# The fourth row's layer norm behind the second sum, the second matrix inside the first quad, and VectorE splits the down weights

## The chip, the cores and the metric

One NeuronCore of one Trainium2 chip runs the whole program. The metric is the time of one execution on the device in microseconds, the median of several runs. Engines: PE is TensorE, DVE is VectorE, ACT is ScalarE, POOL is GpSimd, SP is SyncE, which issues the DMAs.

## The reference, cut to what matters

Four residual layers follow one another on x of shape (2, 2048, 512). Ids choose weights for each of the two batch rows.

```python
x = x + x @ W0[cat] + b0[cat]                                     # L0
x = x + (x @ A[lang].T) @ B[lang].T + emb[lang]                    # L1, rank 16
# L2: expert and shared gated feed-forward, 512 -> 2048 -> 512, mixed by a softmax of token 0
e = (gelu(x @ wi0) * (x @ wi1)) @ wo
s = (gelu(x @ sWi0) * (x @ sWi1)) @ sWo
w = softmax(relu(concat(e[:, 0], s[:, 0]) @ g0) @ g1)
x = x + e * w[0] + s * w[1]
# L3: causal moving average, gate, two modulated traces, two gates, Wout, layer norm over the 512 features
ctx = ema(x, tau_ctx); gated = x * sigmoid([x, ctx] @ Wg + bg)
mod = 0.5 + sigmoid(gelu(x @ Wn1 + bn1) @ Wn2 + bn2)
temporal = sum_d blend[d] * ema(gated * mod[d], tau[d])
out = (gelu(x @ Wsoma + bsoma) * sigmoid(temporal @ Wtemp + btemp)) @ Wout
x = x + (out - mean) / sqrt(var + 1e-5) * gamma + beta
```

## The kernel before, in words

The 4096 positions are worked in four blocks of 1024 (`blk`), each in two halves of 512 columns (`h`). Features lie on the partitions, in four tiles of 128 (`KT`). Every product is made of three matmuls of 128x512 (`three`): each operand is split into a high part (rounded, made by ACT) and a low part (value minus high part, made by DVE or POOL).

**Category product.** L0 and L1 are folded into one 512x512 matrix M per batch row: W0 plus identity, plus a low-rank correction. For row 0 that is made at the start; for row 1 it is made while block 0's second half runs through the category product (`turned`, `codes`, `corrections` on PE, `code_lo`, `matrix_parts`, `bias_column` on DVE, `matrix_hi` on ACT), and SP stores its two parts to DRAM (`pre_hi`, `pre_lo`) ahead of the feed-forward's loads. `category(h, blk)` multiplies a half of x by M; ACT takes the four tiles out of PSUM (`z_tiles`).

**Feed-forward.** 2048 hidden units are worked in 8 pairs of tiles for the expert and 8 for the shared weights: 16 quads `q`. A quad has two passes, s = 0 for Wi0 and s = 1 for Wi1; a pass makes four products of tiles and halves by seven smaller ones (a Strassen-Winograd scheme). For that, the second half's values are combined with the first's (`combos` on DVE: sums T1 to T4, each with a high part by ACT's `combo_part` and a low part by DVE), and the weights are combined by POOL (`combine`), split by ACT (`up_hi`) and POOL (`up_rest`). DVE adds the seven products up (`sums`), ACT applies gelu, DVE multiplies (`gated_up`), ACT and POOL split the result (`high`, `low`), and PE multiplies by the down weights (`down`), whose parts are made by ACT (`down_hi`) and by POOL (`down_rest`, lines 469 to 474). DVE adds each result to an accumulator (`emptied`) and the sum for token 0 (`token0`). PE's order in a quad is pass 0, down of the quad before for half 0, pass 1, down for half 1.

**Rest of a block.** Soma, gate, context, temporal and out products follow. `out_rows(h)` leaves 4 rows of 128 positions in four PSUM banks; `layer_norm(h, i)` on DVE norms one: statistics, aggregate, add of eps, scale by gamma, then, after POOL's inverse root (`inverse_std`), a multiply-add with the residual. For h = 1 the residual is the transposed z2 (`z2_rows`), which ACT copies out of PSUM (`row_copy`), since the same banks take the out product.

**What sets the order.** Each engine runs its own list, written by hand; semaphores join them. Blocks overlap: the category product of block blk + 1 and its `combos` run between the out products of block blk. Then come four norms of half 1 (line 1682), and then the next block's first `sums`. Blocks 1 and 2 are one loop in the program, blocks 0 and 3 stand outside it.

The places the change touches: SP lines 323 to 326, 348 to 415; POOL 469 to 546; PE 608 to 640, 708 to 711, 790 to 828; ACT 881 to 894, 938 to 1020, 1120 to 1138, 1169 to 1200; DVE 1236 to 1249, 1317 to 1320, 1359 to 1408, 1451 to 1500, 1593 to 1613, 1663 to 1685. The order of DVE at the first block's entry is this:

```python
            z_rest(0)
            code_lo(1)
            matrix_parts(1)
            bias_column(1)
            combos(0)
```

Of the kernel before, what the change touches and what calls it, by code (L numbers as in the profile page):

```python
# [38 lines left out]
KT = D // P  # L39
# [26 lines left out]
def build(nc, t, out):  # L66
    ctx = ExitStack()
    with ctx:
# [146 lines left out]
        m_parts = ((w_hi[2], w_lo[2]), (w_hi[1], w_lo[1]))  # L215
        b_raw = (gate_acc[0:6 * RANK, :], units[0:6 * RANK, 0, :])
# [31 lines left out]
        def _(sp):  # L248
# [74 lines left out]
            for row in range(BATCH):  # L323
                sp.wait_ge(m_lo_ready, (row + 1) * KT)
                for pre, w in zip((pre_hi, pre_lo), m_parts[row]):
                    sp.dma_start(pre[PRE + row, :, :, :], w[:, :, :].bitcast(F32)).then_inc(cat_stored[row], ONE_DMA)
# [6 lines left out]
            def body(blk, nxt):  # L333
# [73 lines left out]
                for h in range(HV):  # L407
# [3 lines left out]
                    for i in range(TT):  # L411
                        sp.wait_ge(ids_loaded, IDS)
# [14 lines left out]
        def _(pool):  # L427
# [41 lines left out]
            def down_rest(blk, q, side):  # L469

                pool.wait_ge(down_hi_ready, blk * NQ + q + 1)
                for f in range(2):
                    ins = pool.tensor_tensor(w_lo[2][:, 2 * side + f, :], raw[2][:, f, :], w_hi[2][:, 2 * side + f, :].bitcast(F32), ALU.subtract)
                ins.then_inc(down_split, 1)

# [23 lines left out]
            def body(blk, nxt):  # L499

                def quad(q, side):
# [5 lines left out]
                    else:  # L507
                        down_rest(blk, q, side)
# [5 lines left out]
                    if first:  # L514
                        down_rest(blk, q, side)
                    else:
# [9 lines left out]
                up_rest(1, blk, 0)  # L526
                quad(0, 0)
# [17 lines left out]
                for i in range(TT):  # L545
# [9 lines left out]
        def _(pe):  # L555
# [12 lines left out]
            def category(h, blk, bank_waits, tiles=range(KT)):  # L568
# [3 lines left out]
                for m in tiles:  # L572
# [3 lines left out]
                    for k in range(KT):  # L576
                        if h == 0 and m == 0 and first:
                            pe.wait_ge(m_lo_ready, k + 1)
                        mm = three(ps[:, Z_BANK + m, :], weight(2, k, m), (c_hi[:, k, :], c_lo[:, k, :]) if h and not first else zed(k, h),
# [28 lines left out]
            def corrections(row):  # L608

                pe.wait_ge(code_ready, row + 1)  # L610
                for i in range(KT):
                    if row and i == KT - 1:
                        pe.wait_ge(m_ready, row * KT + 1)
                    pe.matmul(ps[:, M_BANK[row][i], :], p_hi[0:6 * RANK, row, i * P:(i + 1) * P], b_w[row],
                              start=True, stop=True).then_inc(m_done, 1)
                pe.wait_ge(t_ready, row + 1)
# [7 lines left out]
            corrections(0)  # L624
            category(0, 0, lambda m: pe.wait_ge(m_ready, m + 1))
# [1113 lines left out]
```

## Time and profile before

| | us |
|---|---|
| median of 3 runs (lowest, highest) | 2564.8 (2564.41, 2566.57) |
| the profiled execution | 2563.82 |
| its span, first to last instruction | 2562.0 |
| PE busy | 2517.6 |
| DVE busy | 1667.4 |
| POOL busy | 1552.6 |
| ACT busy | 978.1 |

The mean granted clock of TensorE was 0.998. Busy times overlap, so they don't add up to the span; what counts is where PE idles and what ends each wait.

### The profile page before, as it was taken

The numbers are of one execution on the slowest core, as the hardware profiler recorded it, in microseconds if no ns is written. First come the engines' busy times: TensorE is split into PE (matmuls) and PEld (weight loads), VectorE is DVE, ScalarE is ACT, GpSimd is POOL, SyncE is SP. The second block draws the span as 40 slices with busy tenths as digits, with TensorE's granted clock in tenths as the row PEclk, the third lists the DMA queues.
The fourth block names the chain that finished last, engine by engine and source line by source line (L and its number), as shares of the span: only waits on it lengthen the run. The fifth ranks groups of instructions, "written<-read, shape, count | busy, mean of one in ns | idle before, by whom it ended". The sixth has DMA issues, their size and how long they took to land. (4 is left out here: it accounts for less than half of the span.)

```text
span 2562.0 us, 33888 instructions
## 1 busy us (share of the span) xinstructions
PE 2517.6 (98%) x11184; PEld 2076.4 (81%) x11184; DVE 1667.4 (65%) x2533; ACT 978.1 (38%) x1320; POOL 1552.6 (61%) x1481
## 2 busy tenths in 40 slices
PE   6999999999999999999999999999999999999998
PEld 4788888888878888888878888888887888888886
DVE  6656665667866555567776555666877666555577
ACT  4433333334533333324453333332444333333242
POOL 3988887710297777761049777775106877777400
PEclk9999999999999999999999999999999999999999
DMA  5232332223111111221412111213221211121220
GB/s 180 91 107 98 111 110 67 73 107 132 50 67 50 50 57 50 73 93 72 148 37 72 51 56 57 66 49 115 91 99 58 67 49 49 50 73 50 102 87 34
DMA packets 66652, 198.36 MB, mean 77 GB/s; under 512 B 8118, under 2 KB 8630, under 8 KB 60150
## 3 DMA queue, kind: packets, MB, share of 16 engines
q1 hardware_dynamic: 66550, 197.12, 22.1%
q8 instruction: 50, 0.82, 0.1%
q14 instruction: 52, 0.43, 0.1%
HBM read 174.03 MB, written 23.07 MB: 77 GB/s over the span
## 5 line engine op out<-in xcount | busy, mean ns | idle before, releaser
L479 POOL TENSOR_TENSOR p_lo<-units,p_hi 128x512 fp32r<-128x512 f32 x256 | 382.6, 1515 | 320.9 <-ACT p_hi L1004 320.9
L1384 DVE TENSOR_TENSOR act<-ps,act 128x512 f32<-128x512 f32 x576 | 390.0, 686 | 145.5 <-PE ps L560 129.1
L1004 ACT ACTIVATE p_hi<-units 128x512 fp32r<-128x512 f32 x256 | 160.4, 628 | 642.5 <-DVE units L1390 462.9
L558 PE MATMUL ps<-p_hi,w_lo_c 128*128 128x512 f32 x1024 | 399.6, 390 | 0.0
L559 PE MATMUL ps<-p_lo,w_hi_c 128*128 128x512 f32 x1024 | 398.4, 389 | 0.0
L560 PE MATMUL ps<-p_hi,w_hi_c 128*128 128x512 f32 x1024 | 398.4, 389 | 0.0
L465 POOL TENSOR_TENSOR w_lo_a<-raw_a,w_hi_a 128x512 fp32r<-128x512 f32 (+1 forms) x256 | 299.8, 1203 | 158.3 <-ACT w_hi_a L900 158.0
L1417 DVE TENSOR_TENSOR acc<-ps,acc 128x512 f32<-128x512 f32 x480 | 310.5, 686 | 41.2 <-PE ps L560 40.6
L558 PE MATMUL ps<-z_hi,w_lo_a 128*128 128x512 f32 x768 | 300.5, 391 | 10.3 <-DVE wide L1611 3.1
L465 POOL TENSOR_TENSOR w_lo_b<-raw_b,w_hi_b 128x512 fp32r<-128x512 f32 (+1 forms) x256 | 289.7, 1164 | 18.6 <-ACT w_hi_b L900 18.6
L560 PE MATMUL ps<-z_hi,w_hi_a 128*128 128x512 f32 x768 | 298.9, 389 | 0.0
L559 PE MATMUL ps<-z_lo,w_hi_a 128*128 128x512 f32 x768 | 298.9, 389 | 0.0
L491 POOL TENSOR_TENSOR rstd<-mean_var,neg_half 128x1 f32<-128x1 f32 x32 | 17.7, 552 | 449.2 <-DVE mean_var L1603 449.2
L558 PE MATMUL ps<-z_hi,w_lo_b 128*128 128x512 f32 x640 | 249.1, 389 | 0.0
L560 PE MATMUL ps<-z_hi,w_hi_b 128*128 128x512 f32 x640 | 249.0, 389 | 0.0
L559 PE MATMUL ps<-z_lo,w_hi_b 128*128 128x512 f32 x640 | 249.0, 389 | 0.0
L1390 DVE TENSOR_TENSOR units<-act,units 128x512 f32<-128x512 f32 x256 | 215.3, 841 | 24.4
L560 PEld LDWEIGHTS ps<-p_hi,w_hi_c 128*128 128x128 f32 x1024 | 192.2, 188 | 40.0
L558 PEld LDWEIGHTS ps<-p_hi,w_lo_c 128*128 128x128 f32 x1024 | 192.2, 188 | 39.7
L559 PEld LDWEIGHTS ps<-p_lo,w_hi_c 128*128 128x128 f32 x1024 | 192.2, 188 | 39.6
L1384 DVE TENSOR_TENSOR units<-ps,act 128x512 f32<-128x512 f32 x192 | 132.1, 691 | 141.6 <-PE ps L560 103.4
L558 PEld LDWEIGHTS ps<-z_hi,w_lo_a 128*128 128x128 f32 x768 | 144.1, 188 | 45.9 <-issue 4.4
(243 smaller groups left out, 4937.7 us busy)
## 6 DMA issues: line engine op xcount, KB each, us to landing
raw_a<-Wi_in SPq DMA_DIRECT2D x64, 512.0 KB, 3.3
raw_b<-Wi_in SPq DMA_DIRECT2D x64, 512.0 KB, 3.3
raw_c<-Wo_in SPq DMA_DIRECT2D x64, 512.0 KB, 3.6
wide<-g_in SPq DMA_DIRECT2D x8, 1024.0 KB, 5.7
w_hi_a<-pre_hi SPq DMA_DIRECT2D x8, 1024.0 KB, 4.9
w_lo_a<-pre_lo SPq DMA_DIRECT2D x8, 1024.0 KB, 7.0
w_hi_b<-pre_hi SPq DMA_DIRECT2D x8, 1024.0 KB, 4.8
w_lo_b<-pre_lo SPq DMA_DIRECT2D x8, 1024.0 KB, 7.0
```

The costliest lines, as they stand in the source:

```text
L465: ins = pool.tensor_tensor(flat(w_lo[s])[:, cols], raw[s][:, at, :].rearrange("p s n -> p (s n)"), flat(w_hi[s])[:, cols].bitcast(F32), AL ...
L479: pool.tensor_tensor(p_lo[:, i, :], units[:, i, :], p_hi[:, i, :].bitcast(F32), ALU.subtract).then_inc(p_lo_ready, 1)
L491: pool.tensor_tensor(rstd[:, i % 2, :], mean_var[:, i % 2, 1:2], neg_half[:, :], ALU.pow).then_inc(rstd_ready, 1)
L558: pe.matmul(dst, w[1], v[0], start=first, stop=False)
L559: pe.matmul(dst, w[0], v[1], start=False, stop=False)
L560: return pe.matmul(dst, w[0], v[0], start=False, stop=last)
L1004: act.activation(p_hi[:, tile_at, :], units[:, tile_at, :], ACT.Copy).then_inc(p_hi_ready, 1)
L1384: dve.tensor_tensor(dst, ps[:, bank, :], other, ALU.add).then_inc(sum_ready, 1)
L1390: dve.tensor_tensor(units[:, i, :], value, units[:, i, :], ALU.mult).then_inc(p_ready, 1)
L1417: dve.tensor_tensor(dst, ps[:, O_BANK + m, :], src, ALU.add).then_inc(acc_done, 1)
```

## The change

1. `down_rest` moves from POOL's list to DVE's: in each quad it stands behind the sums of pass 0.
2. The matrix of batch row 1 is finished inside the first quad of block 0. PE runs `category(1, 0)` through, then the codes; three corrections and the bias stand between the first and the second product of pass 0, the fourth behind the pass. DVE's `code_lo(1)` stands inside `combos(0)`, the matrix tiles ahead of and behind the first `sums`. ACT's `code_hi(1)` stands inside `late_combos`, its matrix parts inside quad 0. The parts lie in `wide` and `acc` instead of `w_hi[1]` and `w_lo[1]`; SP stores them behind quad 1's loads and waits for the stores.
3. In `late_combos` ACT's first row copy stands at the head, the third z tile is not followed by T4 any more, and the order of the rest shifts by one.
4. At a boundary DVE norms three rows behind `combos`; the fourth row's norm goes into the next block's first `sums`: its scaled part behind the second sum, its result behind the seventh. POOL's inverse root for it stands behind `up_rest(1, blk, 0)`. ACT's `copy_first(1, 0)` waits for that result and stands ahead of `up_hi(0, blk, 1)`. The norms' scratch is `act2[2 + i % 2]`.
5. SP issues the second pass's load of quad 1 for the next block ahead of the store of the fourth row.
6. In the last block ACT copies half 0's z2 rows out of PSUM too, `temporal(1)` waits for these copies and no longer for the norms, and DVE's norms 2 and 3 of half 0 stand between the soma gates.

The diff, cut to its core:

```diff
-        m_parts = ((w_hi[2], w_lo[2]), (w_hi[1], w_lo[1]))
-        b_raw = (gate_acc[0:6 * RANK, :], units[0:6 * RANK, 0, :])
+        m_parts = ((w_hi[2][:, :, :], w_lo[2][:, :, :]), (wide[:, KT:2 * KT, :].bitcast(F32R), half(acc[:, 0], 1).bitcast(F32R)))
+        b_raw = (gate_acc[0:6 * RANK, :], act2[0:6 * RANK, 3, :])
...
@@ SP @@
                         loads(q, *((mine, 0) if q < QF else (shared, QF)))
+                        if q == 1:
+                            store_matrix(1)
+                            sp.wait_ge(cat_stored[1], 2 * ONE_DMA)
...
-                    sp.wait_ge(up_split, passes + 2)
-                    up_weight(1, mine, 1)
...
                     for i in range(TT):
+                        if nxt and h and i == TT - 1:
+                            sp.wait_ge(up_split, passes + PASSES + 2)
+                            up_weight(1, bass.ds(expert1, 1), 1)
...
@@ POOL @@
                     if first:
                         combine(1, blk, q + 1)
-                    else:
-                        down_rest(blk, q, side)
...
-                    if first:
-                        down_rest(blk, q, side)
-                    else:
+                    if not first:
                         combine(1, blk, q + 1)
...
                 up_rest(1, blk, 0)
+                if not (isinstance(blk, int) and blk == 0):
+                    inverse_std(blk * (HV * TT) - 1, TT - 1)
                 quad(0, 0)
...
-                for i in range(TT):
+                for i in range(TT - 1 if nxt else TT):
                     inverse_std(blk * (HV * TT) + TT + i, i)
...
@@ PE @@
-            category(1, 0, lambda m: pe.wait_ge(z_ready, m + 1), range(2))
+            category(1, 0, lambda m: pe.wait_ge(z_ready, m + 1))
             codes(1)
-            category(1, 0, lambda m: pe.wait_ge(z_ready, m + 1), range(2, 3))
-            corrections(1)
-            category(1, 0, lambda m: pe.wait_ge(z_ready, m + 1), range(3, KT))
-            pe.wait_ge(m_ready, BATCH * KT)
-            pe.wait_ge(c_ready, BATCH)
...
                 product(X0, s, A11, lambda k: zed(k, 0))
+                between()
...
+                def second_row():
+                    if zero:
+                        corrections(1, range(3))
+                        bias_correction(1)
...
-                up(0, blk, 0, first=True)
+                up(0, blk, 0, first=True, between=second_row)
+                if zero:
+                    corrections(1, range(3, KT))
                 up(1, blk, 0)
...
-                        if h:
+                        if h and nxt:
                             pe.wait_ge(result_ready, blk * (HV * TT) + (m + 1))
+                        elif h:
+                            pe.wait_ge(z2_copied, blk * TT + (m + 1))
...
@@ ACT @@
-            def late_combos(blk, copy=lambda i: None):
-                copy(0)
-                for j, k in ((T2, 0), (T3, 0), (T3, 1)):
+            def late_combos(blk, copy=lambda i: None, code=lambda: None):
+                copy(0)
+                combo_part(T4, 0, blk)
+                z_part(2, blk)
+                for j, k in ((T2, 0), (T3, 0)):
                     combo_part(j, k, blk)
                 copy(1)
-                for j, k in ((T2, 1), (T4, 1)):
+                code()
+                for j, k in ((T3, 1), (T2, 1), (T4, 1)):
                     combo_part(j, k, blk)
...
                         if s:
                             act.wait_ge(p_ready, (blk * NQ + q) * 4)
+                            if start:
+                                act.wait_ge(result_ready, blk * (HV * TT))
...
                     down_hi(blk, q, side, down_free)
+                    if start and zero:
+                        matrix_hi(1, range(3))
...
+                    if start and zero:
+                        matrix_hi(1, range(3, KT))
+                    if start:
+                        copy_first(1, q)
                     if not tail:
                         up_hi(0, blk, q + 1, pass_done(2 * q))
-                    copy_first(1, q)
+                    if not start:
+                        copy_first(1, q)
...
                     if h and m < 2:
-                        act.wait_ge(result_ready, blk * (HV * TT) + (TT - 1 + m))
+                        act.wait_ge(u_ready, per_tile + KT)
...
+                if not nxt:
+                    for i in range(TT):
+                        row_copy(i, 0)
...
                     early_combos(blk + 1)
-                    z_tiles(1, blk + 1, range(2, 3), u_waits=per_tile + KT)
-                    mid_combos(blk + 1)
-                    z_tiles(1, blk + 1, range(3, KT), u_waits=per_tile + KT)
+                    z_tiles(1, blk + 1, range(2, KT), u_waits=per_tile + KT)
                     late_combos(blk + 1, row_copy)
...
@@ DVE @@
-                low((T2, 0), (T3, 0), (T3, 1), (T2, 1), (T4, 1))
+                low((T2, 0), (T3, 0))
+                code()
+                low((T3, 1), (T2, 1), (T4, 1))
                 z_low(3)
-                for i in range(TT):
+                for i in range(TT - 1):
                     norm(i)
...
                     add(u3, X[2], u2, 3, 1)
+                    if row:
+                        norm_scaled(blk * (HV * TT), 1, TT - 1)
...
                     add((units[:, 1, :], u2)[s], X[2], u2, 7, 4)
+                    if row:
+                        dve.wait_ge(z2_copied, blk * TT)
+                        norm_result(blk * (HV * TT), TT - 1, wide[:, CTX_IN + TT - 1, :])
...
+                def down_rest(q, side):
+
+                    dve.wait_ge(down_hi_ready, blk * NQ + q + 1)
+                    for f in range(2):
+                        ins = dve.tensor_tensor(w_lo[2][:, 2 * side + f, :], raw[2][:, f, :], w_hi[2][:, 2 * side + f, :].bitcast(F32), ALU.subtract)
+                    ins.then_inc(down_split, 1)
...
                     sums(0, q)
+                    down_rest(q, side)
...
+                    if isinstance(blk, int) and blk == 0:
+                        for i in range(3):
+                            matrix_tile(1, i)
+                        bias_column(1)
+                        sums(0, 0)
+                        down_rest(0, 0)
+                        matrix_tile(1, 3)
+                        for i in range(KT):
+                            matrix_rest(1, i)
+                        sums(1, 0)
+                    else:
+                        sums(0, 0, row=True)
+                        down_rest(0, 0)
+                        sums(1, 0)
...
-                    for i in range(TT):
-                        layer_norm(0, i)
+                    layer_norm(0, 0)
+                    layer_norm(0, 1)
                 soma_gate(1, 0)
-                for m in range(1, KT):
+                if not nxt:
+                    layer_norm(0, 2)
+                soma_gate(1, 1)
+                u_rest(1, 0)
+                if not nxt:
+                    layer_norm(0, 3)
+                for m in range(2, KT):
```

`norm_scaled` and `norm_result` are the two halves of the old `layer_norm`: statistics to scale by gamma, and the final multiply-add. `matrix_tile(row, i)` and `matrix_rest(row, i)` are the two steps of the old `matrix_parts`, and `bias_correction` is the second half of the old `corrections`.

## Rows read from the trace of the kernel before

**Rows 1.** The page, part 1: busy us of each engine, share, instructions.
```profile
PE 2517.6 (98%) x11184; PEld 2076.4 (81%) x11184; DVE 1667.4 (65%) x2533; ACT 978.1 (38%) x1320; POOL 1552.6 (61%) x1481
```

**Rows 2.** Waits of PE: engine, line, releaser; total, times, longest.
```profile
PE ps L558 <- issue: 4.8, 3, 1.6
...
PE ps L558 <- DVE wide L1611: 3.1, 1, 3.1
...
PE ps L558 <- DVE act L1384: 2.3, 2, 1.7
...
PE ps L558 <- POOL w_lo_a L465: 1.4, 1, 1.4
```

**Rows 3.** Instructions by line, 200 to 500 us; count, busy, mean ns, idle before.
```profile
L473 POOL TENSOR_TENSOR w_lo_c<-raw_c,w_hi_c 128x512 fp32r<-128x512 f32 x20 | 25.5, 1297 | 0.0
...
L1427 DVE TENSOR_TENSOR gate_in<-ps,gate_in 128x4 f32<-128x4 f32 x9 | 1.5, 162 | 39.6 <-PE ps L560 39.6
```

**Rows 4.** Timeline of PE at the entry: start, length, instruction, idle before.
```profile
42.97 0.39 PE L601 MATMUL ps<-w_hi_b,p_lo 128*128 128x512 f32 x1
...
65.30 0.79 PE L558 MATMUL ps<-c_hi,w_lo_a 128*128 128x512 f32 x1 [8.06 <-DVE c_lo L1293]
```

**Rows 5.** Timeline of DVE at the entry.
```profile
40.42 2.29 DVE L1260 TENSOR_TENSOR z_lo<-acc,z_hi 128x2048 fp32r<-128x2048 f32 x1 [0.78 <-ACT z_hi L866]
...
56.67 0.74 DVE L1278 SCALAR_TENSOR_TENSOR units<-ps,c_col,acc 128x512 f32<-128x512 f32 x1
...
64.56 0.68 DVE L1293 TENSOR_TENSOR c_lo<-acc,c_hi 128x512 fp32r<-128x512 f32 x1
...
78.71 1.42 DVE L1384 TENSOR_TENSOR act<-ps,act 128x512 f32<-128x512 f32 x2 [2.77 <-ACT act L969]
```

**Rows 6.** Timeline of DVE at the first boundary, beside POOL's splitting.
```profile
673.57 2.90 DVE L1293 TENSOR_TENSOR z_lo<-units,z_hi 128x512 fp32r<-128x512 f32 x2
```

**Rows 7.** Stretches: length, busy time of PE to POOL, clock, DMA, GB/s.
```profile
65.30:68.40 3.10, 3.10 (x7) 2.48 (x8) 2.31 (x3) 3.02 (x4) 2.71 (x2) 0.51 0.00 0
...
2531.00:2534.00 3.00, 3.00 (x13) 2.46 (x14) 2.76 (x6) 0.00 (x0) 0.56 (x1) 1.00 0.23 87
```

**Rows 8.** Timeline of POOL at the entry and the first boundary.
```profile
78.28 4.94 POOL L465 TENSOR_TENSOR w_lo_a<-raw_a,w_hi_a 128x512 fp32r<-128x512 f32 x4 [1.30 <-ACT w_hi_a L900]
...
707.21 5.37 POOL L465 TENSOR_TENSOR w_lo_a<-raw_a,w_hi_a 128x512 fp32r<-128x512 f32 x4
```

**Rows 9.** The page, part 6: DMA issues, count, size, us to landing.
```profile
pre_lo<-w_lo_b SPq DMA_DIRECT2D x1, 1024.0 KB, 7.0
```

**Rows 10.** Timeline of ACT at the first boundary.
```profile
680.17 0.59 ACT L1138 ACTIVATE wide<-ps 128x512 f32<-128x512 f32 x1
```

**Rows 11.** Timeline of PE at the first boundary.
```profile
677.36 1.91 PE L810 MATMUL ps<-ident,acc 128*128 128x128 f32 x16
...
680.86 0.47 PE L558 MATMUL ps<-w_hi_b,p_lo 128*128 128x512 f32 x1 [1.58 <-issue]
...
712.72 0.49 PE L558 MATMUL ps<-z_hi,w_lo_a 128*128 128x512 f32 x1 [1.65 <-DVE act L1384]
```

**Rows 12.** Timeline of DVE at the first two boundaries.
```profile
693.83 0.69 DVE L1598 BATCH_NORM_STATS2 stat<-ps 128x6 f32<-128x512 f32 x1
...
695.74 1.68 DVE L1611 SCALAR_TENSOR_TENSOR wide<-act,rstd,wide 128x512 f32<-128x512 f32 x1
...
705.80 2.32 DVE L1384 TENSOR_TENSOR act<-ps,act 128x512 f32<-128x512 f32 x3 [3.53 <-ACT act L969]
...
1327.10 0.69 DVE L1384 TENSOR_TENSOR act<-ps,units 128x512 f32<-128x512 f32 x1 [1.61 <-issue]
```

**Rows 13.** Timeline of DVE in the last block.
```profile
2528.27 0.69 DVE L1598 BATCH_NORM_STATS2 stat<-ps 128x6 f32<-128x512 f32 x1
...
2538.64 0.69 DVE L1586 SCALAR_TENSOR_TENSOR acc<-act,acc 128x512 f32<-128x512 f32 x1
...
2543.11 0.69 DVE L1586 SCALAR_TENSOR_TENSOR acc<-act,acc 128x512 f32<-128x512 f32 x1 [1.06 <-ACT act L1128]
```

More of the change, by code:

```diff
@@ L578, in category @@
                             pe.wait_ge(m_lo_ready, k + 1)
-                        mm = three(ps[:, Z_BANK + m, :], weight(2, k, m), (c_hi[:, k, :], c_lo[:, k, :]) if h and not first else zed(k, h),
+                        mm = three(ps[:, Z_BANK + m, :], weight(2, k, m), (c_hi[:, k, :], c_lo[:, k, :]) if h else zed(k, h),
                                    first=(k == 0), last=(k == KT - 1))
@@ L606, in codes, with corrections @@
                 mm.then_inc(t_done, 1)
-            def corrections(row):
+            def corrections(row, tiles=range(KT)):
                 pe.wait_ge(code_ready, row + 1)
-                for i in range(KT):
+                for i in tiles:
                     if row and i == KT - 1:
@@ L646, in product, with up @@
                 mm.then_inc(up_done, 1)
-            def up(s, blk, q, first=False):
+            def up(s, blk, q, first=False, between=lambda: None):
                 n = blk * PASSES + 2 * q + s
@@ L850, in x_hi @@
                 act.wait_ge(x_loaded[h], blk * ONE_DMA + ONE_DMA)
-                act.activation(c_hi[:, :, :] if h and not (isinstance(blk, int) and blk == 0) else half(z_hi, h), xs(h), ACT.Copy).then_inc(x_hi_ready, 1)
+                act.activation(c_hi[:, :, :] if h else half(z_hi, h), xs(h), ACT.Copy).then_inc(x_hi_ready, 1)
             def z_tiles(h, blk, tiles=range(KT), u_waits=None):
@@ L915, in code_hi, with matrix_hi @@
                 act.activation(p_hi[0:6 * RANK, row, :], ps[0:6 * RANK, CODE_BANK[row], :], ACT.Copy).then_inc(code_hi_ready, 1)
-            def matrix_hi(row):
+            def matrix_hi(row, tiles=range(KT)):
                 dst = m_parts[row][0]
                 act.wait_ge(code_done, row + 1)
-                for i in range(KT):
+                for i in tiles:
                     act.wait_ge(m_ready, row * KT + i + 1)
@@ L1264, in x_lo, with combos @@
                 dve.wait_ge(x_hi_ready, blk * HV + h + 1)
-                hi, lo = (c_hi[:, :, :], c_lo[:, :, :]) if h and not (isinstance(blk, int) and blk == 0) else (half(z_hi, h), half(z_lo, h))
+                hi, lo = (c_hi[:, :, :], c_lo[:, :, :]) if h else (half(z_hi, h), half(z_lo, h))
                 dve.tensor_tensor(lo, xs(h), hi.bitcast(F32), ALU.subtract).then_inc(x_lo_ready, 1)
-            def combos(blk, norm=lambda i: None):
+            def combos(blk, norm=lambda i: None, code=lambda: None):
                 def z(m, h):
@@ L1458, in quad @@
                     sums(1, q)
+                    if first and ffn == 0 and isinstance(blk, int) and blk == 0:
+                        dve.wait_ge(cat_stored[1], 2 * ONE_DMA)
                     for m in range(2):
```

134 lines of the change are left out of this document (67 added, 67 removed).

## The prediction

> **What bounds the kernel now.** I read the page first: TensorE (PE) is busy 2517.6 of 2562.0 us [rows 1], so a change that takes no matmul away can win at most the 44.4 us in which PE idles. Then the waits of PE, longest first. Behind the load of the first weights at the very start, which the change leaves alone, stands one of 8.06 us at the entry of the first feed-forward, behind a low part that VectorE (DVE) makes [rows 4]. Three follow of 1.6 us each (4.8 in all, put down to "issue"), one at each of the three boundaries between blocks; 3.1 us behind a layer norm in the last block; 2.3 us behind DVE sums and 1.4 us behind GpSimd's (POOL's) low part of up weights, at the boundaries too [rows 2]. Last I read the steady feed-forward, 200 to 500 us, by lines [rows 3]: PE has no wait there, DVE waits 39.6 us in nine rows (4.4 us a quad) between the sums of the first pass and the token-0 sum, and POOL spends 25.5 us on twenty instructions for the low part of the down weights, 2.55 us a quad. So the quads decide nothing as they are; entry, boundaries and tail do.
>
> **The low part of the down weights moves from POOL to DVE.** 64 quads, two instructions each. On DVE a 128x512 subtraction takes 0.68 to 0.69 us beside an idle POOL [rows 5]; two beside a working POOL took 2.90 us [rows 6]. So 1.3 to 2.9 us a quad, at a place where DVE waits 4.4 us [rows 3] and where the high part has long been made. I take 1.4 us, hidden: nothing on the path. It would show only where the pair grows past 4.4 us. The row of 2.90 us says that the two engines hinder each other, by 0.76 us an instruction. The Trainium skill (SBUF — State Buffer, "SBUF: two separate sides") speaks against this move: a VectorE instruction with two SBUF inputs and a GpSimd instruction that reads SBUF take one port pair in turn, and the later one blocks wholly. By that rule a new subtraction may wait out a whole POOL instruction, and the time would come out as rival C has it; the rows bear it out in kind, not in that size. POOL gets 2.55 us a quad back, which matters only in the first two quads of a block.
>
> **Entry (block 0).** Before, the combinations of the second half begin behind the second row's matrix work; the eighth low part, which the second product waits for, ends at 64.56 + 0.68 = 65.24 and PE goes on at 65.30 [rows 4, 5]. After, the combinations follow the split that ends at 40.42 + 2.29 = 42.71 [rows 5], and the category product runs through: two of four tiles end at 42.97 [rows 4]; a tile is 12 matmuls at 0.23 us (13 in 3.0 us [rows 7]), 2.8 us, so the others end near 45.8 and 48.5. The first two low parts fall beside POOL's splitting, so I give them 2.9 us [rows 6]; they end near 47.4. From the third sum to the eighth low part DVE took 65.24 - 56.67 = 8.6 us [rows 5], and 0.85 us for the low part of the codes is put in between: 56.85. PE meanwhile does the codes (eight matmuls and small ones, 2.2 us, to 50.7), the first product (six, 1.4 us), and then waits for the codes' low part, some 1.25 us ahead of 56.85; three corrections and eight tiny bias matmuls (estimated at 2 us, under nine matmuls' time) bring it to 57.5. That is 7.8 us sooner than 65.30; the fourth correction (0.4) still stands behind the pass: 7.4. Two things pull at it. First the clock: after the 8.1 us wait the granted clock was 0.51 for 3.1 us (the 1.2 GHz level), seven matmuls in 3.1 us where thirteen stand in 3.0 us at full clock, a loss of 1.5 us. After the 3.1 us wait of the last block the clock stayed at 1.00, its 2.4 GHz level [rows 7]; the new wait, 3.5 us followed by tiny matmuls, lies between, nearest to the second row: I count no loss, and 1.5 us as the lower bound. Second the next chain: behind the seventh sum (57.5, 36 matmuls or 8.2 us, and one sum: 66.6) DVE now does the down weights' low part, one matrix tile and four low parts, seven instructions of 0.6 to 0.75 us, 4.5 to 5.9 with contention, before the sums of the second pass: 71.1 to 72.5 instead of 78.71 [rows 5], 6.2 to 7.6 us sooner. POOL's splitting for quad 1 waits for ScalarE's (ACT's) last matrix tile, the copy and the split, some 2.9 us behind that tile's sum at 68.7: 71.6, then 4.9: 76.5 instead of 78.28 + 4.94 = 83.22 [rows 8], 6.7 sooner. SP's queue: the two stores of the second row's matrix (1 MB each, up to 7.0 us to land [rows 9]) now stand behind quad 1's loads, and SP waits for both ahead of quad 2's: made near 72, landed near 79, where POOL asks for quad 2's weights only behind two low parts, the other split and two more low parts, near 87; hidden, and each us beyond 8 would be paid. In all, **6.5 us**, bounds 3.5 (clock lost, everything contended) and 9 (7.4 and the clock's 1.5).
>
> **Three boundaries.** The 1.6 us: ACT's first row copy, which releases the last matmuls of the block, stands behind a T4 part and another part that come late from DVE; it runs at 680.17 [rows 10], and PE goes on at 680.86 [rows 11]. In the new order it follows the fourth z tile, which PE ends at 677.5: done near 678.8, before the transposes (677.36 + 1.91 [rows 11]). So 1.6 goes, and the next wait decides: when DVE begins the sums of the second pass, and when POOL has split the weights of quad 1. Before, the fourth row's norm took DVE from 693.83 to 695.74 + 1.68 = 697.42 ahead of all sums; the second pass's sums began at 705.80 [rows 12], POOL's split of quad 1 ended at 707.21 + 5.37 = 712.58 [rows 8], and PE, 1.65 late, went on at 712.72 [rows 11]. After, the first sums begin at 693.9; the scaled part of the norm (1.85) lies among them; PE would have begun quad 1 at 712.72 - 1.65 = 711.07; one pass of 42 matmuls (9.6) and 1.6 before that, it now ends the first pass at 699.8, the seventh sum at 700.75; the rest of the norm (0.75 to 1.68) and the down part (1.3 to 2.9) follow: 702.8 to 705.3 instead of 705.80, 0.5 to 3.0 sooner. POOL begins the second pass's split behind the third row's inverse instead of the fourth's, one norm sooner (2.6 us: four took from 2528.27 to 2538.64 [rows 13]); ACT's copy waits for the finished fourth row, so quad 1 is split by 709.6 to 710.1, 2.5 to 3.0 sooner. The second-pass load of quad 1, now issued by SP ahead of the fourth store, is no longer the late one: it had cost POOL under 1 us. I take 1.9 us for two boundaries and 1.5 for the one that crosses the loop, where DVE idles 1.61 us ahead of its sums in any case [rows 12]: **5.3 us**, bounds 1.5 and 8.5 (the three waits of 4.8, the 2.3 and the 1.4).
>
> **Tail.** In the last block PE no longer waits 3.1 us for the first norm, as ACT copies the rows out of their banks. But the out matmuls of half 1 wait for row copies behind ACT's last u part, and that for DVE's fourth soma gate, which began at 2543.11 [rows 13]. DVE's own work to there is the four norms from 2528.27 to 2538.64, 10.4 us [rows 13], and three gates and two low parts of 0.6, 3.0: 13.4, so 2541.65, **1.45 us** sooner; bounds 0.5 and 3.1 (that wait whole).
>
> **Sum.** 0 + 6.5 + 5.3 + 1.45 = 13.25 us off the profiled execution, 2563.8 us (span 2562.0 and 1.8 around it): 2550.6. The median shown, 2564.8, is 1.0 above it: 2551.5. The ends add up to gains of 5.5 and 20.6.
>
> **Rivals.**
> A. Most of it is given back one step later: the first quad's matrix work and the norm among the sums delay DVE so far that entry gives 3.5, each boundary 0.7, the tail 0.7: a gain of 6.3, 2558.5. For it: before, the first quad after the entry ran without a wait but with little room. Against: POOL has 2.55 us less a quad there.
> B. All the waits named vanish: 9 + 8.5 + 3.1 = 20.6, 2544.2. For it: each has its own edit. Against: DVE's work per boundary stays the same, so something is late next.
> C. No change that can be told. Where DVE has no gap, at entry and boundaries, the pair waits out a POOL instruction (25.5 / 20 = 1.28 us [rows 3]) twice: 2 x (0.69 + 1.28) = 3.9 instead of 1.4, 2.5 us more at four places: 10 off the gain, 3.2 left, 2561.6. For it: POOL is in its combining there. Against: the hindered rows show 0.76 an instruction, not 1.28.
> D. Slower. DVE's pair blocks in the steady quads: it starts right behind the seventh sum, POOL is then in its splitting of up weights, and sums of the second pass come late. It decides where the pair takes more than the 4.4 us gap plus some 3 us that PE leaves the next pass's first sum (it is made at the second product, 1.4 us a product, and needed at the sixth: 5.4, less three sums); each further 0.3 us costs 64 x 0.3 = 19 us, which leaves 2570.7. Against: 1.45 us each is what the rows show.
>
> **How the numbers follow.** My forecast has 0.55, A 0.20, B 0.10, C 0.10, D 0.05. Two runs of this kernel can be told apart from 0.2%, 5.1 us, on. Faster by more: 0.85; within: 0.10; slower: 0.05. The range takes in A and what of B lies above 2545.5: 2545.5 to 2558.5; the forecast's own is 2548 to 2555.
>
> **What would show it.** The wait of 8.1 us behind DVE's low part shrinks to some 3.5 us behind the codes' low part, the second product starts near 57.5, and no clock near 0.5 follows; quad 1 of block 0 starts 6 to 7 us sooner. The three waits of 1.6 us are gone from PE's list, the boundary waits behind DVE sums or POOL stay with about 1 us each. The steady quads show no PE wait, and DVE's gap ahead of the token-0 sum falls from 4.4 to 3.0 us. In the last block the temporal matmuls follow at once, and a wait of nearly 2 us appears ahead of the last out matmuls. I'm wrong if PE waits in the steady quads, or if quad 1 of block 0 starts less than 4 us sooner.

## The result and the profile after

The changed kernel takes 2554.75 us (median of 5 runs, 2550.36 to 2555.21) against 2565.2 us for the kernel before (5 runs, 2564.41 to 2566.6). The ratio is 0.9957, its 95% interval 0.9947 to 0.9968: faster by 10.45 us, inside the predicted range and 3.25 us above the predicted 2551.5. The profiled execution took 2554.75 us, its span is 2552.9.

Part 1 of the page of the changed kernel answers to [rows 1]:

```profile
PE 2520.4 (99%) x11184; PEld 2079.8 (81%) x11184; DVE 1750.9 (69%) x2661; ACT 980.5 (38%) x1324; POOL 1397.2 (55%) x1353
```

PE's waits answer to [rows 2] (engine, line, releaser: total, times, longest):

```profile
PE ps L611 <- DVE p_hi L1251: 4.3, 2, 3.2
PE ps L555 <- POOL w_lo_a L471: 2.4, 3, 1.4
PE ps L555 <- issue: 2.1, 1, 2.1
PE ps L555 <- DVE units L1432: 1.9, 3, 1.3
PE ps L555 <- DVE act L1432: 1.7, 2, 1.4
```

In what follows, a matmul waits "for a sum" when DVE has not yet made the sum that reads the bank it writes to, "POOL's split" is the low part of a pass's up weights, and "the pair" is the two subtractions of a quad's `down_rest`, now on DVE. The three 1.6 us waits, the 3.1 us wait and the 8.06 us wait are gone; in their place stand 3.2 us for the codes' low part at the entry (the other 1.1 of that row is the first matrix row's), 2.1 us ahead of the last output rows, and eight smaller ones behind DVE's sums and POOL's split. The page's busy line shows the moved work: DVE 83.5 us more, POOL 155.4 us less.

DVE by line, 200 to 500 us (count, busy, mean ns, idle before), answers to [rows 3]:

```profile
L1508 DVE TENSOR_TENSOR w_lo_c<-raw_c,w_hi_c 128x512 fp32r<-128x512 f32 x20 | 12.8, 684 | 0.0
...
L1480 DVE TENSOR_TENSOR gate_in<-ps,gate_in 128x4 f32<-128x4 f32 x9 | 1.5, 161 | 27.7 <-PE ps L557 27.7
```

In the steady quads an instruction of the pair takes 0.684 us on average, so it is hardly hindered, and the idle time ahead of the token-0 sum falls from 4.4 to 3.1 us a quad (27.7 / 9). PE has no wait there.

The entry on PE (start, length, instruction, idle before) answers to [rows 4], with the first boundary ([rows 11]), a wait of the second and the tail behind it:

```profile
54.66 1.65 PE L611 MATMUL ps<-p_lo,p_hi 96*128 96x512 f32 x3 [3.23 <-DVE p_hi L1251]
56.23 1.86 PE L618 MATMUL ps<-t_col,act 16*128 16x1 f32 x8
58.02 0.80 PE L555 MATMUL ps<-c_hi,w_lo_a 128*128 128x512 f32 x1
...
79.62 0.50 PE L555 MATMUL ps<-z_hi,w_lo_a 128*128 128x512 f32 x1 [0.69 <-POOL w_lo_a L471]
...
694.95 0.50 PE L555 MATMUL ps<-z_hi,w_lo_b 128*128 128x512 f32 x1 [0.35 <-DVE units L1432]
...
706.20 0.49 PE L555 MATMUL ps<-z_hi,w_lo_a 128*128 128x512 f32 x1 [1.43 <-DVE act L1432]
...
1322.86 0.50 PE L555 MATMUL ps<-z_hi,w_lo_b 128*128 128x512 f32 x1 [1.29 <-DVE units L1432]
...
2530.80 1.94 PE L821 MATMUL ps<-ident,acc 128*128 128x128 f32 x16 [0.93 <-ACT act L1143]
2534.81 0.62 PE L555 MATMUL ps<-w_hi_b,p_lo 128*128 128x512 f32 x1 [2.07 <-issue]
```

Stretches behind the entry's and the tail's wait (length, busy time of PE to POOL, clock, DMA, GB/s) answer to [rows 7]:

```profile
54.66:58.02 3.36, 3.36 (x11) 2.60 (x11) 3.36 (x4) 2.16 (x3) 2.54 (x2) 0.50 0.00 0
58.02:63.31 5.29, 5.29 (x14) 4.18 (x13) 4.55 (x7) 3.05 (x4) 5.21 (x7) 0.50 0.21 60
...
2534.80:2538.50 3.70, 3.69 (x9) 2.91 (x10) 0.15 (x1) 1.37 (x3) 0.00 (x0) 0.54 0.02 4
```

After the 3.23 us wait the granted clock is 0.50, the 1.2 GHz level, through both stretches, 8.65 us: the last twelve matmuls take 5.29 us where they take 2.72 at full clock. After the 2.07 us wait it is 0.54 for 3.7 us.

To see where the gain arose, I divided every profiled execution at marks that all kernels share: the start of the second row's transposes (34.91 in the changed kernel, 35.75 before), the start of the gate's eight tiny matmuls in each block (534.20, 1160.58, 1787.63, 2413.82; before 539.50, 1167.16, 1794.89, 2422.75) and the end of the last matmul (2547.55; before 2556.18). Differences in us:

| kernel | entry: transposes to first gate | boundary 1 | boundary 2 | boundary 3 | tail: last gate to last matmul |
|---|---|---|---|---|---|
| before | 503.75 | 627.66 | 627.73 | 627.86 | 133.43 |
| after | 499.29 | 626.38 | 627.05 | 626.19 | 133.73 |
| after, profiled again | 497.97 | 626.40 | 627.03 | 626.10 | 132.17 |
| filler at the entry (e1) | 496.51 | 626.36 | 626.92 | 626.17 | 132.13 |
| filler at the tail (e2) | 496.69 | 626.34 | 627.01 | 626.17 | 132.17 |
| both fillers (e7) | 496.47 | 626.35 | 626.93 | 626.12 | 132.18 |
| late pair (e3) | 496.75 | 625.84 | 627.11 | 625.62 | 133.79 |
| both fillers, late pair (e6) | 496.57 | 625.82 | 627.10 | 625.61 | 132.14 |
| both fillers, no pair (e9) | 496.50 | 625.30 | 626.67 | 625.02 | 132.14 |
| pair on GpSimd (e4) | 500.78 | 625.55 | 627.21 | 625.81 | 132.17 |
| norm ahead of all sums (e5) | 499.46 | 629.66 | 628.17 | 627.90 | 133.79 |
| pair spread, earlier split (e8) | 498.49 | 626.27 | 627.15 | 626.10 | 132.16 |
| before, row copy first (b1) | 505.08 | 627.51 | 627.80 | 627.86 | 134.98 |
| before, filler at the entry (b2) | 502.33 | 627.49 | 628.91 | 630.13 | 134.74 |

Between the two profiled executions 9.1 us of span went: 4.46 at the entry, 1.28, 0.68 and 1.67 at the boundaries, -0.30 in the tail; 0.84 lies ahead of the first mark and 0.47 behind the last matmul. The 0.84 is not the change: over these executions the first mark lies anywhere from 34.60 to 36.45, without regard to the kernel.

### The profile page after: what moved, and what is told of

Its sections match the earlier page's. It is cut to its first block, busy times and chain, and to the rows that moved or that the text cites. A ratio compares the mean times of both kernels' runs of the same rounds, so it can differ in the third digit from the quotient of the medians.

```text
span 2552.9 us, 33900 instructions
## 1 busy us (share of the span) xinstructions
PE 2520.4 (99%) x11184; PEld 2079.8 (81%) x11184; DVE 1750.9 (69%) x2661; ACT 980.5 (38%) x1324; POOL 1397.2 (55%) x1353
## 4 chain that ended last, share of the span: by engine, by line
PE 89%; DVE 4%; issue 4%; POOL 2%; ACT 1%; DMA 0%; DVEq 0%; SPq 0%; POOLq 0%; ACTq 0%
PE ps L555 29%; PE ps L557 29%; PE ps L556 29%; POOL w_lo_a L471 1%; DVE stat L1397 1%; DVE wide L1409 0%; DVE act L1403 0%; POOL w_lo_b L471 0%; DVE units L1636 0%; DVE z_lo L1285 0%; DMA wide<-W_in 0%; PE ps L589 0%; DVE act L1432 0%; DVE z_lo L1312 0%; POOL rstd L490 0%
```

## The experiments

My theory was that the gain is short because TensorE's clock falls behind the two new waits and because DVE's pair hinders GpSimd at the boundaries. The main rival was that DVE and GpSimd are late there in any case.

**Fillers (e1, e2, e7).** In the two waits TensorE gets matmuls whose result nobody reads.

```diff
 def second_row():
     if zero:
+        for i in range(14):
+            pe.matmul(ps[:, 3, :], operands(w_hi[0], A11, 0), zed(0, 0)[0], start=True, stop=True)
         corrections(1, range(3))
...
 z2_rows(1)
+if not nxt:
+    pe.wait_ge(scaled_ready, blk * (HV * TT) + 1)
+    for i in range(9):
+        pe.matmul(ps[:, ROW_BANK[0][0], :], c_hi[:, 0, 0:P], w_hi[1][:, 0, :], start=True, stop=True)
 out_rows(1)
```

> The changed kernel with 14 matmuls of 128x512 into an unused bank placed in TensorE's 3.23 us wait ahead of the second row's corrections; their result is overwritten by a correction. Theory (the clock fell because of that wait, and that costs what the entry is short of): the granted clock stays at 1.00 from 50 to 65 us, the three corrections take about 0.86 us instead of 1.65 and the bias about 1.05 instead of 1.86, the second product starts near 56.5 instead of 58.02, its twelve slow matmuls take 2.7 us instead of 5.29, and the end is 3 to 4 us sooner (about 2551). Rival 1 (the small matmuls lower the clock, not the wait): the clock falls all the same and the time stays within 0.5 us of 2554.75. Rival 2 (VectorE and GpSimd would have been late anyway): the clock stays up, but a new wait of 2 us or more stands ahead of the second pass or of quad 1, and the end moves by less than 1.5 us.

Measured: 2550.42 us (2550.16 to 2551.98). PE's timeline of that kernel, and behind it the same stretch by clock:

```profile
54.64 0.96 PE L611 MATMUL ps<-p_lo,p_hi 96*128 96x512 f32 x3
55.53 1.05 PE L618 MATMUL ps<-t_col,act 16*128 16x1 f32 x8
56.51 0.50 PE L555 MATMUL ps<-c_hi,w_lo_a 128*128 128x512 f32 x1
...
76.82 0.50 PE L555 MATMUL ps<-z_hi,w_lo_a 128*128 128x512 f32 x1 [1.22 <-POOL w_lo_a L471]
```

```profile
54.66:57.02 2.36, 2.36 (x13) 1.89 (x14) 2.36 (x3) 2.15 (x3) 1.56 (x2) 1.00 0.03 7
57.00:62.00 5.00, 5.00 (x24) 3.98 (x22) 4.94 (x8) 1.87 (x4) 5.00 (x6) 1.00 0.00 0
```

The clock stays at 1.00 across the same corrections and tiny matmuls, so they don't lower it by themselves; in the changed kernel it was 0.50 already from 53.50 to 54.60, inside the wait and ahead of the first of them. The entry is 2.78 us shorter than in the profiled changed kernel. Part of the second rival holds: a wait of 0.58 us for DVE's first sum appears and the one for POOL's split grows from 0.69 to 1.22, so that of 4.1 us of slow clock (1.49 in the corrections and tiny matmuls, 3.36 against 1.87 us, and 2.57 in the twelve behind them) the end felt 2.78.

> The changed kernel with 9 matmuls of 128x512 into an unused bank placed in the 2.07 us wait ahead of the last output rows. Theory (the clock fell after that wait and took back 1.1 us of the tail's 1.32): the nine slow matmuls of 0.42 us apart become 0.23 us apart, and the end after the last product comes 1.0 to 1.3 us sooner (about 2553.6). Rival (the last norms, not TensorE's clock, set the end): the output matmuls are quicker and the end moves by less than 0.3 us.

Measured: 2553.13 us (2550.15 to 2554.34), and a tail of 132.17 instead of 133.73: 1.56 us, as the theory says and a little more. But the same 132.17 stands in the second profile of the unfilled kernel. And at the entry, which e2 leaves as it is, the clock fell for a shorter time. The stretch behind the wait, in e2:

```profile
54.33:59.33 5.00, 5.00 (x18) 4.02 (x19) 4.97 (x5) 2.17 (x3) 4.18 (x3) 0.67 0.00 0
59.33:64.33 5.00, 5.00 (x23) 4.06 (x23) 4.90 (x10) 3.55 (x5) 4.51 (x7) 0.99 0.28 105
...
2531.90:2535.60 3.70, 3.70 (x17) 3.05 (x18) 0.78 (x2) 1.30 (x3) 0.00 (x0) 1.00 0.02 4
```

So whether the clock falls behind these waits, and for how long, differs between executions of the same code. That made the next two runs necessary.

> The changed kernel with the fillers of both places, 14 matmuls in the entry's wait and 9 in the tail's. Theory (the spread of the changed kernel, 2550.4 to 2555.2, is the clock falling or not behind these two waits, up to 2.8 us at the entry and 1.4 to 1.6 at the tail): all five executions lie within 0.5 us of 2550.2, with a mean clock of 0.999. Rival (the spread has another source): the five lie 2 us or more apart, as they do without fillers.

Measured: 2550.82 us (2550.29 to 2551.5), five executions within 1.2 us, all with a mean clock of 0.999. A little wider than I wrote, far from the rival's 2 us.

> The changed kernel as it is, beside the others on the same chip. Theory (its spread is the clock behind two waits): five executions spread over 2550 to 2555.5, with mean clocks from 0.999 down to 0.995 that fall as the time rises, while the kernel with both fillers stays at 2550 to 2551.5. Rival (the earlier spread was a chance of that chip): all within 1 us.

Measured: 2553.31 us (2550.5 to 2554.71); the one of 2550.5 has a mean clock of 0.999, the four others 0.996 or 0.997. Its profiled execution shows the middle case, a fall at the entry and none in the tail:

```profile
56.20:61.20 5.00, 5.00 (x15) 3.96 (x16) 4.97 (x5) 2.16 (x3) 4.19 (x3) 0.50 0.00 0
61.20:66.20 5.00, 5.00 (x21) 4.05 (x20) 4.44 (x9) 3.12 (x5) 4.62 (x7) 0.88 0.30 105
...
2534.97:2538.50 3.53, 3.53 (x16) 2.92 (x17) 0.65 (x2) 1.36 (x3) 0.00 (x0) 1.00 0.02 5
```

But for the 0.5 to 1.9 us that stay in the kernels with both waits filled (e6 to e9), the spread of the changed kernel is thus shown to be the clock behind two waits: entries of 496.7, 498.0 and 499.3, tails of 132.2 and 133.7.

**The kernel before with a filler (b2).** 34 such matmuls behind the first product of block 0.

> The kernel before with 34 matmuls of 128x512 into an unused bank in block 0's wait of 8.06 us behind the first product. Theory (the clock falls behind that wait too, and there it costs 1.5 us or less, so that the kernel before lost less to the clock than the changed one does): clock 1.00 from 57 to 70 us, the twelve slow matmuls quick, and an end 0.5 to 1.5 us sooner than before (about 2564). Rival (before loses as much as the changed kernel, so the clock cancels in the comparison): 2.5 us or more sooner. Second rival (the sums behind it hide the loss): no change.

Measured: 2565.92 us (2563.26 to 2567.59, 11 runs), ratio 1.0001 (0.9992 to 1.001). At the entry the profile is as the theory has it: 8.06 us of wait become 0.34, the clock is 1.00 from 64.28 on and the entry is 1.42 us shorter. Yet the time is the same. In the profiled execution the clock fell elsewhere, behind a 2.21 us wait at 1967.61 (boundary 3, 2.27 us longer, of which 0.79 is the longer wait: 2.21 instead of 1.42) and behind the 3.08 us wait of the last block, behind which it had stayed at 1.00 in [rows 7]:

```profile
2531.87:2535.60 3.73, 3.73 (x11) 2.98 (x12) 3.35 (x9) 0.00 (x0) 0.58 (x2) 0.61 0.28 100
```

The row-copy run below shows the same fall there (0.56 for 3.7 us). Boundary 2 lost 1.18 us at full clock: one product of DVE, which took 0.69 us in the profile of the kernel before (at 1337.33), takes 1.83 beside POOL's split, and PE is late behind it.

```profile
1334.80 1.83 DVE L1393 TENSOR_TENSOR units<-act,units 128x512 f32<-128x512 f32 x1
```

In the executions without a profile the clock does not account for it either. Nine of the eleven have a mean clock of 0.998 and take 2564.8 to 2567.4 us; the kernel before has 0.998 in four of its 21 executions on that chip, and they take 2562.3 to 2563.4. So the filler does keep the clock up, and about as much as that gives is lost elsewhere. That it is lost as at boundary 2, by DVE and POOL meeting at other moments, is shown for the profiled execution alone.

**The pair on the other engine (e4).** The low part of the down weights goes back to GpSimd in every quad, at its old places (the essence of the edit):

```diff
 # gpsimd, quad(q, side)
+if first: down_rest(blk, q, side)
 # vector
-sums(0, q); down_rest(q, side)
+sums(0, q)
```

> The changed kernel with the low part of the down weights back on GpSimd in every quad, at the places it had before. Prediction's step (this part of the change is worth nothing in the steady quads, either engine has room): no new wait of TensorE in the steady quads, and, since at the boundaries VectorE's pair no longer stands between the sums, 0 to 4 us sooner (2551 to 2555). Rival (this part is what carries the gain: GpSimd is the late engine at the boundaries): GpSimd's split of quad 1 comes no sooner, its low parts in quad 0 are 2.5 us later, and the time goes up by 2 us or more (2557 and above).

Measured: 2553.73 us (2553.53 to 2554.62). No PE wait in the steady quads. At the entry it costs 1.49 us at the same clock (500.78 against 499.29), where PE now waits for ScalarE's copy:

```profile
101.66 0.50 PE L566 MATMUL ps<-z_hi,w_lo_b 128*128 128x512 f32 x1 [1.98 <-ACT act L988]
```

and boundaries 1 and 3 are 0.83 and 0.38 us shorter, the second 0.16 longer: 0.44 us of net worth for this part, from one profiled execution of either kernel.

**The pair at the boundaries (e3, e6, e9, e8).** In blocks after the first, e3 and e6 exchange two lines; e9 leaves the pair out but for 8 columns; e8 puts its halves behind the first and second sum of the second pass and lets ScalarE make quad 1's high part earlier in block 0.

```diff
 sums(0, 0, row=True)
-down_rest(0, 0)
 sums(1, 0)
+down_rest(0, 0)
```

> The changed kernel with VectorE's low part of the first quad's down weights behind the second pass's sums at the three boundaries (block 0 as it is). Theory (beside GpSimd's combining that pair takes 2.37 us and lengthens three of GpSimd's steps from 0.74 to 1.19, and both the 0.35 us wait for the sums and the 1.43 us wait for the split of quad 1 come from that): both waits shrink to under 0.3 us, GpSimd's split of quad 1 starts 1.3 us sooner, and each boundary is 1.3 to 1.7 us shorter, 4 to 5 us in all (about 2550.5). Rival (the pair was needed early: the reload of the down and up weights behind it comes late): a wait of similar size at quad 1 or 2, and a time within 1 us of 2554.75 or above.

DVE and POOL of the changed kernel at the first boundary, to which this answers ([rows 12] and [rows 8] before):

```profile
696.94 2.37 DVE L1508 TENSOR_TENSOR w_lo_c<-raw_c,w_hi_c 128x512 fp32r<-128x512 f32 x2
699.23 2.31 DVE L1432 TENSOR_TENSOR act<-ps,act 128x512 f32<-128x512 f32 x3
```

```profile
696.42 1.19 POOL L459 TENSOR_TENSOR raw_b<-raw_b 128x256 f32<-128x256 f32 x1
697.57 1.18 POOL L460 TENSOR_TENSOR raw_b<-raw_b 128x256 f32<-128x256 f32 x1
698.72 1.19 POOL L462 TENSOR_TENSOR raw_b<-raw_b 128x256 f32<-128x256 f32 x1
...
700.68 5.38 POOL L471 TENSOR_TENSOR w_lo_a<-raw_a,w_hi_a 128x512 fp32r<-128x512 f32 x4
```

Both engines slow down: the pair takes 2.37 us instead of 1.28, three combining steps 1.19 instead of 0.73. The Trainium skill (SBUF — State Buffer, "SBUF: two separate sides") says that a VectorE instruction with two SBUF inputs and a GpSimd instruction that reads SBUF take one port pair in turn, the later one waiting until the other's whole instruction is done; the rows agree that each holds up the other, by about 0.5 us an instruction here.

Measured: 2554.17 us (2551.07 to 2555.43). PE's wait for the split is gone at the boundaries. The wait of 0.35 us stays, and rightly: it is for the fifth sum of the first pass (694.21 + 0.68 in the changed kernel), which stands ahead of the pair in either order. But the pair now falls beside POOL's next split, and quad 1's first sum, right behind it, comes late for PE (DVE, then PE):

```profile
705.68 3.48 DVE L1508 TENSOR_TENSOR w_lo_c<-raw_c,w_hi_c 128x512 fp32r<-128x512 f32 x2
```

```profile
709.82 0.50 PE L555 MATMUL ps<-t_hi,w_lo_a 128*128 128x512 f32 x1 [0.28 <-DVE act L1432]
```

Matched matmul by matmul, e3 is 1.35 us ahead at quad 1's start, and about 0.8 of that is given back up to this matmul (713 in the changed kernel's time). The reload of the down weights, the rival's reason, is late too, as ScalarE waits 5.14 us for it up to 712.97, but no wait of PE follows from that. Boundary 1 gains 0.54, boundary 3 0.57, boundary 2 nothing. Theory in kind, a quarter in size; the median lies within the rival's 1 us, since a gain of this size drowns in the spread of the clock.

> Both fillers, and the pair of the first quad's down weights behind the second pass's sums at the boundaries. Theory (the parts add up, since they lie in different places): 1.0 us below the kernel with both fillers, from the first and the third boundary 0.5 us each and nothing from the second (about 2549.7). Rival (with the clock up at the entry the pair's place makes no difference any more): the same as both fillers, within 0.3 us.

Measured: 2549.43 us (2548.94 to 2550.52), ratio 0.9941 (0.9928 to 0.9955); the parts add up. This is the fastest version that leaves nothing out, 3.9 us under the changed kernel's 2553.31 on the same chip.

> Both fillers, and at the three boundaries the low part of the first quad's down weights is left out but for 8 columns of one half, so the output is not the reference's there. Theory (at the first and the third boundary the pair on VectorE, 2.37 us beside GpSimd's combining, is what the boundary term was short by): the waits of 1.43 and 1.38 us go, nothing is given back behind them, and these two boundaries are 1.1 to 1.6 us shorter; the second, whose wait of 1.29 us is for the seventh sum ahead of the pair, gains 0.4 at most. In all 2.5 to 3.5 us below both fillers (about 2547.8). Rival (GpSimd or ScalarE is late by itself): waits of 1 us and more for the split of quad 1 stay, less than 1 us in all.

Measured: 2548.62 us (2548.29 to 2548.75). Against both fillers the boundaries are 1.05, 0.26 and 1.10 us shorter, 2.41 in all: that is the whole price of the pair there, a little under what I wrote for the first and the third. The waits of 1.3 us at boundary 2 and of 0.3 us at the others stay. They are for the fifth sum of the first pass, not for the seventh as I had written: at boundary 2 that sum ends at 1322.12 + 0.68 = 1322.80, and PE goes on at 1322.86.

> Both fillers; at the boundaries the two halves of VectorE's low part of the first quad's down weights stand behind the first and the second sum of the second pass, where VectorE waited 0.67 us each for TensorE when the pair had been put last; and in block 0 ScalarE makes the high part of quad 1's up weights ahead of the last matrix tile and the copy. Theory (the boundary gain is short because the pair stands beside GpSimd's combining, and the pair put last fell beside GpSimd's next split, 3.48 us, and gave 0.8 us of the 1.35 back): the waits of 1.43 and 1.38 us at the first and third boundary go and nothing of it is given back, 1.1 to 1.4 us each; the second boundary keeps its 1.3 us wait and gains 0.1 to 0.5; at the entry the 1.22 us wait for GpSimd's split goes, 0.8 to 1.2 us. In all 3 to 4.5 us below the kernel with both fillers alone (about 2546.5). Rival (something else at the first quad is late by as much): new waits take most of it, less than 1.5 us.

Measured: 2553.22 us (2552.03 to 2553.91), slower than both fillers by 2.4. The boundaries stay as they were (the sums are late by what the pair takes), and at the entry the earlier split runs beside DVE's four low parts of the matrix (DVE, POOL and PE, one after the other):

```profile
69.82 5.75 DVE L1268 TENSOR_TENSOR acc<-acc,wide 128x512 fp32r<-128x512 f32 x4
```

```profile
69.90 6.26 POOL L471 TENSOR_TENSOR w_lo_a<-raw_a,w_hi_a 128x512 fp32r<-128x512 f32 x4 [1.14 <-ACT w_hi_a L916]
```

```profile
76.23 0.50 PE L555 MATMUL ps<-t_hi,w_lo_b 128*128 128x512 f32 x1 [2.42 <-DVE act L1439]
```

They took 2.48 us in e1, when POOL had not begun; PE waits 2.42 us for the sum behind them. My theory falls for both edits: work moved beside the other engine's work, not freed.

**The norm behind the second sum (e5) and the row copy (b1).** e5 calls the fourth norm in the loop ahead of the sums again (and GpSimd its inverse); b1 is the kernel before with the first row copy moved ahead.

```diff
-for i in range(TT - 1):
+for i in range(TT):
     norm(i)
...
-sums(0, 0, row=True)
+sums(0, 0)
```

> The changed kernel with the fourth row's layer norm ahead of all sums of the next block's first pass again, all else as changed. Theory (part of the boundary gain comes from this step): the first sums of the pass start about 2.6 us later, TensorE waits for them in the first pass, and the three boundaries lose 1 to 2 us each: the distances from one block's gate to the next, 626.4, 627.1 and 626.2 us now, go up by 1 to 2, in all 3 to 6 us (2557 to 2560, with the clock's own spread on top). Rival (the step only moves the same VectorE work from before the first sum to between the second and the third; the seventh sum, for which TensorE waits, comes at the same moment): the distances change by less than 0.4 us each.

Measured: 2561.08 us (2555.88 to 2565.58, 11 runs). The boundaries lose 3.28, 1.12 and 1.71 us, 6.1 in all, of which 1.5 at the first is a slow clock behind a wait of 1.95 us in quad 1. Without that slow clock the three boundaries would be within 0.5 us of the kernel before. PE waits for the first sums:

```profile
694.50 0.50 PE L553 MATMUL ps<-t_hi,w_lo_a 128*128 128x512 f32 x1 [1.33 <-DVE act L1430]
...
1325.61 0.50 PE L553 MATMUL ps<-t_hi,w_lo_a 128*128 128x512 f32 x1 [2.85 <-DVE act L1430]
...
1952.23 0.47 PE L553 MATMUL ps<-t_hi,w_lo_a 128*128 128x512 f32 x1 [1.37 <-DVE act L1430]
```

> The kernel before with one thing of the change alone: at the boundaries ScalarE's first row copy stands ahead of the two high parts that preceded it. Theory (without the norm behind the second sum the four norms just take the wait over): the three waits of 1.58 us ahead of the last output rows go, new waits for the first sums of about the same size come in the first pass, and the distances from gate to gate change by less than 0.5 us each. Rival (the copy alone carries the boundary gain): each distance is 1.2 us or more shorter, about 2561.

Measured: 2567.14 us (2563.42 to 2567.79, 11 runs), ratio 1.0007 (0.9998 to 1.0016). The three waits shrink to 0.4 to 0.5 us and the distances stay (627.51, 627.80, 627.86): the time is waited for later, for example at boundary 2:

```profile
1310.67 0.50 PE L558 MATMUL ps<-w_hi_b,p_lo 128*128 128x512 f32 x1 [0.41 <-ACT wide L1142]
...
1328.02 0.50 PE L558 MATMUL ps<-t_hi,w_lo_a 128*128 128x512 f32 x1 [2.05 <-DVE act L1388]
```

So the earlier copy gains nothing by itself, and the norm behind the second sum is what turns it into time. The norm's new place without the earlier copy was not run; nor were parts 2, 5 and 6 of the change taken out one by one, so what they are worth is read from the waits that went.

## Why the prediction was right or wrong

- **Low part of the down weights: 0.** Right as a sum, by e4's 0.44 us, and its cover in the steady quads is as read. But that the sum comes near 0 is luck: it is the difference of two things that I did not price, 1.49 us won at the entry and 1.05 lost at the boundaries. Rival D did not come, as no steady quad waits. Rival C's hindrance did come, but at the boundaries alone and smaller: the pair takes 2.37 us at the first and 2.4 at the others, where C had 3.9.
- **Entry: 6.5 us.** Measured 4.46. The failed step is "I count no loss". The rest of the chain was well sized. With the clock up, in e1, whose first mark lies 0.85 sooner than before and is allowed for here, the second product starts at 56.51 + 0.85 = 57.36 (57.5 predicted) and the second pass's sums at 72.15 (71.1 to 72.5); only POOL's split of quad 1 is 1.1 late, as it ends at 71.86 + 4.91 + 0.85 = 77.62 (76.5). The entry is then 503.75 - 496.51 = 7.24 us shorter. Of this, 1.42 is the loss that the kernel before had there (b2: 502.33); with the clock up in both, the edit gives 5.82. The profiled execution lost 2.78 of the 7.24 to the clock, and quad 1 starts at 79.62 instead of 84.50, 4.88 sooner where I had 6 to 7, and 0.84 of that lies ahead of the first mark. I had taken "no loss" from one execution in which the clock stayed up behind a 3.1 us wait; b1 and b2 show it falling behind that same wait. My lower bound for the loss, 1.5, was too small as well.
- **Boundaries: 1.9 + 1.5 + 1.9.** Measured 1.28, 0.68 and 1.67. The mechanism was right, a term was off. The second pass's sums came where I put them (699.23, and 5.30 of gain up to there: 704.5, predicted 702.8 to 705.3). POOL's split of quad 1 did not: 700.68 + 5.38 = 706.06, with the 5.30 it is 711.36 against 709.6 to 710.1. I had lengthened DVE's pair for hindrance and not POOL's combining, three steps by 0.45: 1.35 us. e9 prices the pair at 2.41 us over the boundaries, more than the 1.67 that the sum is short by. At boundary 2, DVE idles 1.53 us ahead of its first sum, and the norm's scaled part among the sums, done only after that, makes PE wait 1.29 us for the fifth sum; I had the idle time but not this.
- **Tail: 1.45.** DVE's part came out: its fourth gate starts at 2532.88 instead of 2543.11, 10.23 sooner, of which 8.92 was already there when the first norm began: 1.31. With the clock up the tail gained 1.26 (133.43 to 132.17). In the profiled execution the new 2.07 us wait, which I named, was followed by a slow clock, which I did not: -0.30.
- **The sum.** 13.25 predicted, 10.45 measured in the medians. The priced parts gave 7.79 of it in the profiled executions; the rest is 0.84 ahead of the first mark, 0.47 behind the last matmul and about 1.4 by which the median of the kernel before lies above its profiled execution. That 2554.75 still falls inside my own 2548 to 2555 is luck in part. Of the rivals, A was nearest: something is given back, but by the clock and GpSimd, not by DVE's matrix work. Executions with the clock up, 2550.36 and e7's median of 2550.82, lie beside the predicted 2551.5.

## What to carry to other kernels

A wait of 2 to 3 us on TensorE had two prices here, its length and the slow clock that followed it in some executions (up to 2.78 us of time). One profiled execution says nothing reliable of the second, so put it into the range at full size. Matmuls whose result nobody reads kept the clock up in such a wait; whether that saves time has to be measured, as it did in the changed kernel and not in the kernel before. Where VectorE and GpSimd subtract or add side by side in SBUF, lengthen both in the sum, and look for the place where the other engine is idle before moving work. An edit that removes a wait is worth what the next engine in line has to spare: price the pair of edits together, not each wait.

## What the hardware showed that I had not expected

- The clock behind the same 3.08 us wait of the kernel before was 1.00 in one execution and 0.56 and 0.61 in two others; behind the changed kernel's entry wait it came back after one of three times (entries of 496.7, 498.0, 499.3). With TensorE fed through both waits, all five executions had 0.999.
- Four matrix low parts took 2.48 us with GpSimd idle and 5.75 beside its split, which itself grew from 4.91 to 6.26.
